# Turning the adjacency masks of a graph-attention kernel by transposing DMAs instead of TensorE

**Profiler page.** The page is one execution under the profiler, slowest core; times in us unless marked ns, Lnnn a source line. Parts: engine busy times, 40 slices in busy tenths (PEclk is TensorE's granted clock), DMA queues, the critical chain, the costliest instruction groups (busy, mean ns, idle before and its releaser), DMA issues.

```text
span 906.3 us, 22685 instructions
## 1 busy us (share of the span) xinstructions
PE 867.4 (96%) x7696; PEld 765.9 (85%) x7696; DVE 770.4 (85%) x2005; ACT 238.1 (26%) x650; POOL 156.9 (17%) x582
## 2 busy tenths in 40 slices
PE   5479999999999999899999999989999999999996
PEld 4358888888888888788888888878888888888885
DVE  4398899898889989798989889889888998989962
ACT  4222222222223222223232222322222322211111
POOL 0002121121211112111112121112121111211111
PEclk9679999999999999999999999999999999999998
DMA  7399999877899987769887889977888997779600
GB/s 266 60 263 246 232 247 258 241 223 198 218 212 234 267 255 203 198 190 259 228 260 193 221 210 225 251 240 212 205 211 216 231 274 247 211 180 232 229 25 25
DMA packets 141174, 194.74 MB, mean 215 GB/s; under 512 B 21552, under 2 KB 71472, under 8 KB 141104
## 3 DMA queue, kind: packets, MB, share of 16 engines
q1 hardware_dynamic: 107312, 176.96, 72.8%
q10 hardware_dynamic: 33792, 16.85, 6.4%
HBM read 176.95 MB, written 16.84 MB: 214 GB/s over the span
## 4 chain that ended last, share of the span: by engine, by line
PE 93%; DVE 3%; DMA 3%; issue 1%; ACT 0%; DVEq 0%; POOL 0%; SPq 0%; POOLq 0%
PE acc L464 25%; PE acc L466 25%; PE acc L462 25%; PE ps_w L451 9%; PE ps_t L435 6%; PE ps_x L419 3%; DVE w L717 1%; DMA xg<-in_x 1%; DMA s_rows<-words 1%; DVE mask L689 0%; DMA a_sb<-in_L_gnn_a 0%; DVE v L726 0%; PE acc L409 0%; DVE xT L615 0%; DVE st L652 0%
## 5 line engine op out<-in xcount | busy, mean ns | idle before, releaser
L464 PE MATMUL acc<-v,w 128*128 128x257 f16 x2048 | 563.3, 275 | 0.0
L462 PE MATMUL acc<-v,w 128*128 128x257 f16 x2048 | 558.8, 273 | 0.0
L466 PE MATMUL acc<-v,w 128*128 128x257 f16 x2048 | 556.8, 272 | 0.0
L717 DVE SCALAR_TENSOR_TENSOR w<-s1r,cq,ps_t 128x512 f32<-128x512 f32 x512 | 348.4, 742 | 0.0
L462 PEld LDWEIGHTS acc<-v,w 128*128 128x128 f16 x2048 | 198.5, 97 | 30.5
L466 PEld LDWEIGHTS acc<-v,w 128*128 128x128 f16 x2048 | 202.0, 99 | 26.2
L464 PEld LDWEIGHTS acc<-v,w 128*128 128x128 f16 x2048 | 199.2, 97 | 25.9
L689 DVE TENSOR_SCALAR mask<-adj_q 128x2048 fp8e4<-128x2048 int32 x128 | 176.5, 1379 | 2.3 <-issue 2.3
L533 ACT ACTIVATE yb<-yb,nb,rs 128x256 f32<-128x256 f32 x128 | 76.9, 601 | 291.1 <-POOL nb L394 291.1
L549 ACT ACTIVATE xT<-ps_x 128x256 f16<-128x256 f32 x128 | 49.0, 383 | 320.5 <-PE ps_x L419 320.3
L615 DVE SCALAR_TENSOR_TENSOR xT<-ps_x,xT 128x256 f16<-128x256 f32 x129 | 54.5, 423 | 77.7 <-ACT xT L549 69.7
(11 more groups left out here) (52 smaller groups left out, 270.2 us busy)
## 6 DMA issues: line engine op xcount, KB each, us to landing
adj_q<-in_adj SPq DMA_DIRECT2D x128, 1024.0 KB, 9.8
xg<-in_x SPq DMA_DIRECT2D x33, 512.0 KB, 5.1
xr<-in_x SPq DMA_DIRECT2D x32, 512.0 KB, 12.3
out_y<-yb ACTq DMA_DIRECT2D x32, 512.0 KB, 9.1
s1r<-s_rows SPq DMA_DIRECT2D x32, 256.0 KB, 4.1
s_rows<-words ACTq DMA_DIRECT2D x32, 2.0 KB
w_sb<-in_L_gnn_W SPq DMA_DIRECT2D x1, 256.0 KB, 2.8
a_sb<-in_L_gnn_a SPq DMA_DIRECT2D x1, 2.0 KB, 2.5
```

The lines of the kernel that those rows point to most:

```text
L462: mm = pe.matmul(out, w_half[:, gpar, t, HIGH, c * P:(c + 1) * P], v[:, par, t, HI, 0:DV], start=(t == 0), stop=False)
L464: mm = pe.matmul(out, w_half[:, gpar, t, HIGH, c * P:(c + 1) * P], v[:, par, t, LO, 0:DV], start=False, stop=False)
L466: mm = pe.matmul(out, w_half[:, gpar, t, LOW, c * P:(c + 1) * P], v[:, par, t, HI, 0:DV], start=False, stop=(t == NT - 1))
L717: last = nc.vector.scalar_tensor_tensor(out=w[:, 1 - gpar, c * TQ + j], in0=s1r[:, 1 - gpar], scalar=cq[:, i, j:j + 1], in1=edges[:, j * G ...
```

**Timings so far.**

| what | value |
| --- | --- |
| time of the profiled execution | 908.12 us |
| its span in the profile | 906.3 us |
| TensorE matmul busy | 867.4 us, 96% |
| VectorE busy | 770.4 us, 85% |
| ScalarE busy | 238.1 us, 26% |
| GpSimd busy | 156.9 us, 17% |
| chain that ended last | TensorE 93%, VectorE 3%, DMA 3% |
| of that chain, L435 (`ps_t`) | 6% |
| load queue | 107312 packets, 176.96 MB, 72.8% of 16 engines' span |
| store queue | 33792 packets, 16.85 MB, 6.4% |
| median from issue to landing: `adj_q`, `xr`, `xg` | 9.8, 12.3, 5.1 us |

**Computes.**

```python
# x [8, 2048, 256] f32, adj [8, 2048, 2048] i32, W [256, 256], a [512, 1]
Wh = jnp.einsum('bnd,od->bno', h, W)
s1 = Wh @ a1
s2 = Wh @ a2
e = leaky_relu(s1[:, :, None] + s2[:, None, :], negative_slope=0.2)
e = jnp.where(adj > 0, e, -9e15)
attention = softmax(e, axis=-1)
h_prime = jnp.einsum('bij,bjd->bid', attention, Wh)
return layernorm(x + h_prime, axis=-1)      # over the features, eps 1e-5
```

**Change tried.** The mask now lies as f16 pairs of bytes, and a DMA with a transpose, issued from SyncE, writes the turned mask of a quarter to SBUF (`maskT`); TensorE's four transposes of a step and their PSUM banks are gone. The mask is made in two instructions of half the elements, which read `adj_q` at every fourth column, and six steps ahead instead of five. The four instructions that make `w` read their mask from SBUF, every second byte, instead of from PSUM. The loads of `adj_q` and `xr` go to ScalarE's queue; SyncE keeps `xg`, `s1r` and the transposes. A tile of `x` and of the output holds every fourth row of a group instead of 128 neighbouring rows, so that a partition's four rows are 4 KB in one piece.

```diff
+        mask = sb("mask", [P, TQ, TQ, 2, P, 2], F8)
+        maskT = sb("maskT", [P, TQ, 2 * TQ, P], F16)
...
             def x_rows(X):
-                return xf[bass.ds(X * GR, GR), :].rearrange("(c p) d -> p c d", p=P)
+                return xf[bass.ds(X * GR, GR), :].rearrange("(p c) d -> p c d", p=P)
...
+            def transpose_quad(c, masks, weights):
+                known(masks, weights)
                 wait(sp, mask_ok, masks)
+                wait(sp, w_ok, weights)
+                sp.sem_inc(turn, 1)
+                sp.dma_start_transpose(maskT[:, c], mask16[:, c])\
+                  .then_inc(maskT_in[c], 16)
...
                 for c in range(4):
-                    if not static or -1 <= G < GROUPS - 2:
-                        load_quad(G + 2, c, G * 4 + 4 + c + 1)
+                    if not static or TQ <= G * 4 + c + 6 < STEPS:
+                        transpose_quad((c + 2) % TQ, G * 4 + c + 7, G * 4 + c + 3)
...
# TensorE
-                    if at.split:
-                        wait(pe, mask_ok, m + 1)
-                        wait(pe, w_ok, m - 1)
-                        for i in range(TQ):
-                            t = c * TQ + i
-                            mm = pe.transpose(ps_t[c % 2][:, i * P:(i + 1) * P],
-                                              mask[:, t * P:(t + 1) * P], ident[:])
-                        mm.then_inc(maskT_ps, 1)
...
# ScalarE
-                    act.dma_start(outf[bass.ds(group * GR, GR), :].rearrange("(c p) d -> p c d", p=P),
+                    act.dma_start(outf[bass.ds(group * GR, GR), :].rearrange("(p c) d -> p c d", p=P),
                                   yb[:, slot]).then_inc(stored[slot], 16)
...
+                    if at.load:
+                        quad, X = (c + 2) % TQ, at.G + (c + 10) // TQ
+                        wait(act, mask_ok, at.s + 7)
+                        act.dma_start(adj_q[:, quad], adjf[bass.ds(X * GR, GR), quad * QC:(quad + 1) * QC]
+                                      .rearrange("(p r) j -> p r j", r=R)).then_inc(adj_in[quad], 16)
+                    if c == 1 and at.split:
+                        if isinstance(at.G, int) and at.G < 1:
+                            wait(act, xT_ps, 12 + 4 * (at.G + 1))
+                        wait(act, bn_ok, at.G * 4 + B0)
+                        act.dma_start(xr[:, 1 - gpar], x_rows(at.G + 1)).then_inc(xr_in[1 - gpar], 16)
...
# VectorE
-                        nc.vector.tensor_scalar(
-                            mask[:].bitcast(F8)[:, slot * QC * R:(slot + 1) * QC * R].rearrange("p (j r) -> p r j", r=R),
-                            adj_q[:, slot], 0, -1.0, ALU.is_gt, ALU.mult, saturate=False).then_inc(mask_ok, 1)
+                        for h in range(2):
+                            half = nc.vector.tensor_scalar(
+                                mask[:, slot, :, h].rearrange("p c k e -> p e c k"),
+                                adj_q[:, slot].rearrange("p (e h) (k c) -> p h e c k", h=2, c=TQ)[:, h],
+                                0, -1.0, ALU.is_gt, ALU.mult, saturate=False)
+                        half.then_inc(mask_ok, 1)
...
-                        wait(dve, maskT_ps, m + 1)
+                        wait(dve, maskT_in[c], (at.G + 2) * 16)
...
-                        edges = ps_t[i][:].bitcast(F8)
+                        edges = maskT[:, c].bitcast(F8).rearrange("p (t h) (q e) -> p t e (h q)", h=2, e=2)
                         for j in range(TQ):
-                            last = nc.vector.scalar_tensor_tensor(out=w[:, 1 - gpar, c * TQ + j], in0=s1r[:, 1 - gpar],
-                                                                  scalar=cq[:, i, j:j + 1],
-                                                                  in1=edges[:, j * GR:(j + 1) * GR],
-                                                                  op0=ALU.max, op1=ALU.mult)
+                            last = nc.vector.scalar_tensor_tensor(
+                                out=w[:, 1 - gpar, c * TQ + j].rearrange("p (e q) -> p e q", e=2),
+                                in0=s1r[:, 1 - gpar].rearrange("p (e q) -> p e q", e=2),
+                                scalar=cq[:, i, j:j + 1], in1=edges[:, j], op0=ALU.max, op1=ALU.mult)
```

More of the change, by code:

```diff
@@ L104, in gat_kernel @@
         adj_q = sb("adj_q", [P, TQ, R, QC], I32)
-        mask = sb("mask", [P, N])
+        mask = sb("mask", [P, TQ, TQ, 2, P, 2], F8)
+        maskT = sb("maskT", [P, TQ, 2 * TQ, P], F16)
         w = sb("w", [P, 2, NT, GR])
@@ L132, in gat_kernel @@
         spare = sb("spare", [P, 12])
-        ps_t = [psum(f"ps_t{i}", [P, 512]) for i in range(2)]
+        ps_g = psum("ps_g", [P, 512])
         acc = [psum(f"acc{i}", [P, 512]) for i in range(2)]
@@ L146, in gat_kernel @@
         x_in = [sem(f"x_in{i}") for i in range(2)]
+        x_first = [sem(f"x_first{i}") for i in range(2)]
         xr_in = [sem(f"xr_in{i}") for i in range(2)]
@@ L151, in gat_kernel @@
         mask_ok = sem("mask_ok")
-        maskT_ps = sem("maskT_ps")
+        turn = sem("turn")
+        maskT_in = [sem(f"maskT_in{i}") for i in range(TQ)]
         w_ok = sem("w_ok")
@@ L209, in gat_kernel @@
         g_xr, g_y, g_sq, g_out = xr[:, 0, 0], yb[:, 0, 0], yb[:, 0, 1], yb[:, 1, 0]
-        g_ps_t = acc + ps_t
+        g_ps_t = acc + [ps_g, ps_w[1]]
         g_s2_dram = s1_dram.rearrange("(b g) c -> b (g c)", b=B)
+        mask16 = mask[:].rearrange("p s t h k e -> p (s t h k e)").bitcast(F16).rearrange("p (s j) -> p s j", s=TQ)
         word_half = words[:].bitcast(F16).rearrange("p s (k h) -> p s k h", h=2)
@@ L238, in __init__ @@
                 self.first_masks = last and self.G == -3
-                self.mask = not last or TQ <= self.s + 5 < STEPS
+                self.mask = not last or TQ <= self.s + 6 < STEPS
+                self.load = not last or 2 * TQ <= self.s + 10 < STEPS
         def wait(eng, s, value):
@@ L272, in x_rows, with load_quad @@
             def x_rows(X):
-                return xf[bass.ds(X * GR, GR), :].rearrange("(c p) d -> p c d", p=P)
-            def load_quad(X, c, masks):
+                return xf[bass.ds(X * GR, GR), :].rearrange("(p c) d -> p c d", p=P)
+            def load_quad(X, c):
                 src = adjf[bass.ds(X * GR, GR), c * QC:(c + 1) * QC].rearrange("(p r) j -> p r j", r=R)
-                known(src.offset * 4, masks)
+                sp.dma_start(adj_q[:, c], src).then_inc(adj_in[c], 16)
+            def transpose_quad(c, masks, weights):
+                known(masks, weights)
                 wait(sp, mask_ok, masks)
-                sp.dma_start(adj_q[:, c], src).then_inc(adj_in[c], 16)
-            sp.dma_start(xg[:, 0], x_rows(0)).then_inc(x_in[0], 16)
-            sp.dma_start(xg[:, 1], x_rows(1)).then_inc(x_in[1], 16)
-            for c in range(4):
-                load_quad(0, c, 0)
+                wait(sp, w_ok, weights)
+                sp.sem_inc(turn, 1)
+                sp.dma_start_transpose(maskT[:, c], mask16[:, c])\
+                  .then_inc(maskT_in[c], 16)
+            for i in range(2):
+                sp.dma_start(xg[:, i], x_rows(i)).then_inc(x_in[i], 16)
+            for i in range(2):
+                sp.dma_start(xr[:, i], x_rows(2 + i)).then_inc(x_first[i], 16)
+            for c in range(4):
+                load_quad(0, c)
+            for c in range(4):
+                transpose_quad(c, c + 1, 0)
+                load_quad(1, c)
+            sp.wait_ge(xT_ps, 4)
+            sp.dma_start(xg[:, 0], x_rows(4)).then_inc(x_in[0], 16)
             def group(b, gp, gpar, par):
@@ L296, in group @@
                     sp.dma_start(s1r[:, gpar], src).then_inc(s1_in[gpar], 16)
[L298 to L303, removed]
-                for c in range(4):
-                    if not static or -1 <= G < GROUPS - 2:
-                        load_quad(G + 2, c, G * 4 + 4 + c + 1)
[L308 to L313, removed]
+                for c in range(4):
+                    if not static or TQ <= G * 4 + c + 6 < STEPS:
+                        transpose_quad((c + 2) % TQ, G * 4 + c + 7, G * 4 + c + 3)
+                    if c == 0 and (not static or 0 <= G <= GROUPS - 5):
+                        src = x_rows(min(G + 5, GROUPS - 1) if static else G + 5)
+                        known(G * 4 + 16, src.offset * 4)
+                        wait(sp, xT_ps, G * 4 + 16)
+                        sp.dma_start(xg[:, (gpar + 1) % 2], src).then_inc(x_in[(gpar + 1) % 2], 16)
             for g in range(GN):
@@ L414, in _, with x_tile @@
             PARTS = ((0, 0), (1, 0), (0, 1))
-            def x_tile(u):
+            def x_tile(u, rows=xg):
                 for kb in range(KB):
-                    mm = pe.transpose(ps_x[:, kb * P:(kb + 1) * P], xg[:, u // 4, u % 4, kb * P:(kb + 1) * P], ident[:])
+                    mm = pe.transpose(ps_x[:, kb * P:(kb + 1) * P], rows[:, u // 4, u % 4, kb * P:(kb + 1) * P], ident[:])
                 mm.then_inc(xT_ps, 1)
@@ L441, in group @@
```

(19 more changed lines are left out.)

**Effect.** The edit cost 25.7% of the run time.

The changed kernel took 1158.1 us (median of 4 runs, 1134.68 to 1172.34) against 907.07 us before. The ratio is 1.257, with a 95% interval of 1.251 to 1.263; it is worked out from executions in the fast state alone, which for the changed kernel are the two shorter ones (1134.68 and 1148.31 us, mean 1141.5), while the median is over all four. The profiled execution is the longest, 1172.34 us, with a span of 1170.5 us.

The account below looks back on a forecast made before the run. TensorE was taken to set the pace, with VectorE close behind and DMA a doubt: 908 us less 56 us for the transposes, plus about 20 us for VectorE and DMA stalls, gives about 872 us, range 850 to 925 us.

Parts of the forecast that it names:

- TensorE's term: TensorE's chain, which sets the pace: removing four transposes saves 0.44 us a step, 56 us in all, giving near 852 us.
- the second doubt: DMA engines, busy 0.82 at 227 GB/s: transposes add 0.26 MB a step, some 285 GB/s wanted, some stalls likely.
- Their latency alone should be hidden: Transposing DMAs: the turned masks have about two steps to land, so latency by itself should cost nothing.
- VectorE's term: VectorE, about 6.0 us a step: second mask instruction adds some 0.1 us, landing at 6.0 to 6.3 us.
- the rival: VectorE's mask instructions lose contiguous-read speed: 2.3 us, step 6.9 us, kernel about 930 us; chance of slower 0.26.

**Why the prediction was wrong.**

It was wrong in direction and in size: it gave 872 us, 850 to 925, and the kernel took 1158.1 us.

**The main cause** is the transposing DMAs running beside the adjacency loads. With the transposing DMAs left out and all else of the change in place, the kernel took 928.3 us, so they cost about 230 of the 251 us (213 of 234 by the two shorter of the changed kernel's four executions, which average 1141.5 us). With the adjacency loads left out instead, and the transposing DMAs kept, it took 923.3 us, and a transposing DMA landed in a median of 3.1 us and not of 19.6 us. With an ordinary copy of the same bytes in as many 256-byte pieces it took 971.9 us. So of the 230 us, 14.5 us are the bytes (a copy in 2 KB rows took 942.9 us), 29 us are the small pieces, and about 186 us (170 from the 1141.5) come only when the DMA turns the data while large loads run beside it. These parts are differences of single runs.

**TensorE's term did not come to bear.** I took off 0.44 us a step for the transposes, 56 us in all. TensorE did lose work (867.4 us busy before, 835.9 us in the run without transposing DMAs), but it was no longer the engine that set the end, so no run shows whether the 56 us were right.

**The step that failed is the second doubt, DMA.** I counted a transposing DMA as 0.26 MB more a step, found that some 285 GB/s would be wanted, and put the stalls of VectorE and DMA together at about 20 us. The DMA part alone measured 230 us. Bytes were the wrong measure, and so were packets. The run with the ordinary 256-byte copies moved the same 228 MB in as many packets at 235 GB/s; the changed kernel got 195 GB/s, with the packets of its two queues under way for 105% of 16 engines' span. The times add up to more than their parts: without the transposing DMAs the two queues took 76.4% of 926.5 us, or 708 us; without the adjacency loads the queue of the transposing DMAs took 38.1% of 921.4 us, or 351 us, less the 113 us (12.2% of 926.5) that its other transfers took in the first of these runs, so 238 us. That makes 946 us, but the changed kernel shows 104.8% of 1170.5 us, or 1227 us. The traces' packets show where it grew: a 256-byte packet of the transposing DMAs was under way for a mean of 28 ns without the adjacency loads and 47 ns beside them, while one of the ordinary copies took 28 ns beside the same loads; the loads' own 2 KB packets went from 124 to 141 ns.

**"Their latency alone should be hidden" failed with it**, though this is a part of the price and not an extra one. I gave the turned masks two steps to land. The chain of the changed kernel shows DMAs of 22 and 23 us in a loop of mask, transposing DMA, weights that spans three steps, 9.5 us each in that stretch. Yet latency is the smaller part: with masks made seven steps ahead in place of six the kernel still took 1113.7 us, and with the load of `xg` moved ahead of the transposing DMA as well, 1104.9 us. SyncE's queue may be why more lead helps little: issuing one transposing DMA took it a median of 6.05 us in the changed kernel (6.6 us in the last of these runs), and 1.24 us with no adjacency loads beside it. What holds the issuing back is not shown.

The Trainium skill says of this, in Advanced Engine Details and Errata, section X-Bar Transpose (TRN2): "TRN2 transpose DMAs are as fast as regular DMAs". Beside other large transfers the runs disagree: beside the adjacency loads the transposing DMAs landed in 19.6 us and ordinary copies in as many pieces in 11.3 us, and the kernels took 1158.1 and 971.9 us. The measurement decides. No run timed the ordinary copies without the loads.

**VectorE's term was too small, and the rival had it nearly right.** I expected the second mask instruction to add about 0.1 us. The mask went from one instruction of 1.38 us to two of 1.10 us, and VectorE's busy time from 770.4 to 856.0 us, or from 6.0 to 6.7 us a step. In the run without transposing DMAs VectorE was busy for 98.6 us of 100 and its step took 6.79 us on average, where I had expected 6.0 to 6.3 us. The prediction's rival (mask instructions that lose the speed of contiguous reading) had 6.9 us and 930 us for the kernel. That run took 928.3 us, 21 us more than the kernel before and 76 us more than the 852 us that TensorE's term alone would give. The closeness to 930 is partly luck: 6.9 us is 0.26 us above 6.64, which over 128 steps makes about 940 us. So the rest of the change was a loss even without the transposing DMAs. That the mask instructions made it one is read from the busy times; no run put their old reading order back. The w instructions stayed where they were (742 ns before, 746 ns after); reading the mask from SBUF gave nothing.

The rate per element of the mask went from 0.67 ns (1379 / 2048) to 1.07 ns (1093 / 1024). The Trainium skill bears on that in Vector Engine (DVE) Microarchitecture Reference, section 5.2 Measured stream behaviour on trn2: a port keeps its full rate only while consecutive elements come in pairs of neighbouring 4-byte words. The new instructions read single words 16 bytes apart, and the trace agrees in direction; but the step of the output changed with them, and no run here took the two apart.

**What stays open** is where in the DMA hardware the turning and the loads hold each other up, and why the time under way rises by some 280 us beyond the sum of both. A high share under way is no proof by itself: the run with the ordinary 256-byte copies had 101% from 400 to 800 us, with VectorE busy for 93% of it. And how much of the effect is work of the DMA engines and how much is latency in the loop and in SyncE's queue is bounded only by the two runs with more lead. No run varied the size of the loads or kept the two streams from being in flight together.

**What to carry to other kernels.**

Before work is moved from a full engine to DMA, try that very kind of DMA beside the large stream that will run with it. Here neither bytes (14.5 us) nor packets (29 us) told the price: a transposing DMA that landed in 3.1 us without the adjacency loads took 19.6 us beside them. And when the engine that sets the pace is relieved by 0.44 us a step while the next one is at 90%, the second one's added work decides; here a mask read in a new order cost it 0.7 us a step (176.5 us of mask instructions before, 270.7 us in the run without transposing DMAs). More lead and another order of the queue took off 53 us and moved the wait from one transfer to the next, which points to a shared resource, and not to one latency, as the larger part of the limit.

**What the runs showed of the hardware that was not expected.**

- A transposing DMA of 256 KB from SBUF to SBUF went in 1,024 packets of 256 bytes and 32 small ones; without the adjacency loads it was issued in 1.24 us and landed 3.1 us after the issuing began, beside them in 6.05 and 19.6 us. An ordinary copy in as many pieces was issued in 0.60 us and landed in 11.3 us beside the same loads.
- The loads suffered from it too: an adjacency load of 1 MB landed in 16.0 us beside the transposing DMAs, in 8.9 us beside ordinary 256-byte copies, in 10.8 us beside copies in 2 KB rows, and in 9.1 us with nothing in their place.
- A VectorE instruction that reads 1024 int32 values, each 16 bytes from the last, and writes one byte for each took 1.10 us; one that read 2048 neighbouring values took 1.38 us.
